# A decoder layer on eight cores: keys and queries stacked by way of a scratch in HBM, more warm-up products, and new call orders

**Profile.** The page is one execution under the profiler, slowest core; times in us unless marked ns, Lnnn a source line. Parts: engine busy times, 40 slices in busy tenths (PEclk is TensorE's granted clock), DMA queues, the critical chain, the costliest instruction groups (busy, mean ns, idle before and its releaser), DMA issues.

```text
span 258.9 us, 6223 instructions; the slowest of 8 cores (256.2 to 258.9 us)
## 1 busy us (share of the span) xinstructions
PE 243.1 (94%) x2092; PEld 218.3 (84%) x2092; DVE 165.5 (64%) x565; ACT 204.1 (79%) x764; POOL 85.2 (33%) x82
## 2 busy tenths in 40 slices
PE   6899999999999999999999999999999899987970
PEld 6888899899899899798987889889989599867960
DVE  1476625554446764766388726646867876998996
ACT  2768897577777989989699899789999699964531
POOL 7001631014032333235303432744335564643000
PEclk9799999999999999999999999999999999999996
DMA  5996604345025000023332002430013400100021
GB/s 120 331 320 197 203 3 130 70 114 159 1 53 153 3 1 3 0 101 88 94 71 81 4 1 65 105 80 0 4 41 91 105 13 1 42 3 0 3 79 42
DMA packets 11551, 19.23 MB, mean 74 GB/s; under 512 B 2304, under 2 KB 3072, under 8 KB 11520
## 3 DMA queue, kind: packets, MB, share of 16 engines
q1 hardware_dynamic: 11520, 18.83, 26.1%
HBM read 11.48 MB, written 1.05 MB: 48 GB/s over the span
## 4 chain that ended last, share of the span: by engine, by line
PE 71%; DVE 11%; ACT 7%; issue 5%; POOL 3%; DMA 2%; SPq 0%; ACTq 0%; DVEq 0%; POOLq 0%
PE bank_qk L347 13%; PE bank_y L352 12%; PE bank_scores L431 6%; PE bank_pt L347 6%; PE bank_hc L442 5%; PE bank_pt L525 4%; PE bank_hc L347 4%; PE bank_qk L363 3%; PE bank_qk L501 3%; PE bank_scores L516 3%; ACT e_sb L692 2%; PE bank_pv L542 2%; DMA pT<-in_weights 2%; ACT p_sb L746 2%; PE bank_pt L363 2%
## 5 line engine op out<-in xcount | busy, mean ns | idle before, releaser
L1116 POOL TENSOR_TENSOR p_sb<-p_sb,rsum 128x512 f32<-128x512 f32 x32 | 35.3, 1107 | 61.8 <-DVE rsum L958 61.7
L746 ACT ACTIVATE p_sb<-p_sb,negmax 128x128 f32<-128x128 f32 x128 | 49.7, 392 | 2.0 <-DVE negmax L951 1.6
L692 ACT ACTIVATE e_sb<-bank_scores,negmax 128x128 f32<-128x128 f32 x128 | 45.1, 386 | 4.3 <-DVE negmax L883 4.3
L1093 POOL TENSOR_TENSOR vn<-v_sb,rsum 128x512 f32<-128x512 f32 x16 | 17.7, 1106 | 77.2 <-DVE rsum L889 76.2
L951 DVE CUSTOM_DVE_ANT_0 p_sb<-bank_scores,tbias 128x128 f32<-128x128 f32 x128 | 29.2, 285 | 9.5 <-PE bank_pt L525 4.7
L692 ACT ACTIVATION_READ_ACCUMULATOR e_sb<-bank_scores,negmax 128x1 f32 x128 | 28.8, 225 | 0.0
L883 DVE TENSOR_REDUCE negmax<-bank_scores 128x8 f32<-128x1024 f32 x16 | 19.5, 1219 | 13.4 <-PE bank_scores L431 13.4
L746 ACT ACTIVATION_READ_ACCUMULATOR p_sb<-p_sb,negmax 128x1 f32 x128 | 24.3, 190 | 0.0
L753 ACT COPY pT<-bank_pt 128x512 f32<-128x512 f32 x28 | 16.4, 586 | 4.5 <-PE bank_pt L525 4.3
L352 PE MATMUL bank_y<-lw_hi,ctx_lo 128*128 128x256 f32 x64 | 18.8, 294 | 0.0
L431 PE MATMUL bank_scores<-q_sb,k_sb 64*128 64x128 f32 x256 | 18.6, 285 | 0.1
(11 more groups left out here) (220 smaller groups left out, 720.7 us busy)
## 6 DMA issues: line engine op xcount, KB each, us to landing
k_stack<-kz_hi SPq DMA_DIRECT2D x32, 64.0 KB, 2.0
q_stack<-q_hi SPq DMA_DIRECT2D x32, 64.0 KB, 2.0
x<-in_weights SPq DMA_DIRECT2D x6, 256.0 KB, 7.8
pT<-in_weights SPq DMA_DIRECT2D x5, 256.0 KB, 5.4
r_sb<-in_weights SPq DMA_DIRECT2D x5, 256.0 KB, 3.4
h_sb<-in_weights SPq DMA_DIRECT2D x4, 256.0 KB, 6.2
x_res<-in_x SPq DMA_DIRECT2D x4, 256.0 KB, 4.8
c_raw<-in_cT SPq DMA_DIRECT2D x4, 256.0 KB, 3.2
```

What stands on the lines that cost most here:

```text
L692: last = act.activation(e_sb[:, s, hh, b, :], SS[:, hh, s * T + b * P:s * T + (b + 1) * P], ACT.Exp, bias=negmax1[:, hh, s, b:b + 1], accu ...
L746: last = act.activation(p_sb[:, j % 2, h, :], p_sb[:, j % 2, h, :], ACT.Exp, scale=-1.0, bias=negmax2[:, j % 2, h:h + 1], accum_out=sums2[ ...
L1093: pool.tensor_tensor(vn[:, :, :].rearrange("p b (h d) -> p b h d", d=HD), v_sb[:, half, :, unit * D:(unit + 1) * D].rearrange("p b (h d) - ...
L1116: pool.tensor_tensor(p_sb[:, j % 2, :, :], p_sb[:, j % 2, :, :], rsum2[:, j % 2, :].unsqueeze(2).to_broadcast([P, REP, P]), ALU.mult)\
```

**Timings so far.**

| | before |
|---|---|
| median of three runs | 259.49 us (259.3 to 259.79) |
| the profiled execution, its own time | 260.71 us |
| its span (core 5), first to last instruction | 258.9 us |
| PE busy | 243.1 us (94%) |
| PEld, ACT, DVE, POOL busy | 84%, 79%, 64%, 33% |
| PE of the chain that ended last | 71% |
| PE's waits named by the profile, longest | 1.9 us for the first weights, 1.0 us for the ones, 0.9 us before scores_x(0), 0.7 us for h_lo |
| one issue of a stacking transfer on SyncE, median | 0.575 us |
| DMA share, in 6.5 to 19.5 us and in 40 to 80 us | 1.00 and 0.38 |

**Computes.**

```python
x = _layernorm(x + attn(x, ...))                # H=16, P=64
x = _layernorm(x + xattn(x, ctx, ctx, side, mask, Wq, Wk, Wv, Wo, tbw))
x = _layernorm(x + ffn(x, W_fc, W_proj))
# in xattn: H=16, G=4, D=16
q = (query @ Wq).reshape(B, S, H, D).transpose(0, 2, 1, 3)
k = (key @ Wk).reshape(B, S, G, D).transpose(0, 2, 1, 3)
scores = jnp.einsum('bhqd,bhkd->bhqk', q, jnp.repeat(k, 4, axis=1)) * SCALE
ct = jnp.cumsum(session_deltas, axis=1)
scores += time_bias_weight * jnp.log1p(abs(ct[:, :, None] - ct[:, None, :]))[:, None]
w = softmax(scores + mask)
```

**Modification.** Keys (and likewise queries) of a group are first written whole to a scratch tensor in HBM, the high part as soon as ScalarE has made it and the low part after VectorE has made it (2 transfers of 256 KB), and when both have landed three transfers of 256 KB read them back into the three row blocks of the stack. That is 10 transfers per group where there were 24, but 2.5 MB where there were 1.5 MB. The buffers that ScalarE overwrites for the next group are now free when the two writes have landed. The scores wait for the whole stacks and not for halves of them. There are 13 warm-up calls in place of 10, and all five lists of calls are put in a new order (SyncE's and the places of TensorE's that differ at the start and at the end are shown; ScalarE's, VectorE's and GpSimd's are reordered in the same manner, without new work).

```diff
-STACK_DMAS = 16 * 2 * TERMS
+STACK_DMAS = 16 * TERMS
+SENT_DMAS = 16 * 2
...
+        k_rows = nc.dram_tensor("k_rows", (GROUPS, 2, P, 2, T), F32, kind="Internal").ap()
+        q_rows = nc.dram_tensor("q_rows", (GROUPS, 2, P, DC, T), F32, kind="Internal").ap()
...
-            def stack_rows(dst, at, lo, hi, order, done):
+            def rows_sent(g, rows, lo, hi, rounded, made, done):
+                sp.wait_ge(rounded, g + 1)
+                sp.dma_start(rows[g, 1], hi.bitcast(F32)).then_inc(done, 16)
+                sp.wait_ge(made, g + 1)
+                sp.dma_start(rows[g, 0], lo.bitcast(F32)).then_inc(done, 16)
+
+            def rows_stacked(g, dst, rows, order, done):
+                sp.wait_ge(s2_mm, past(UNITS * g))
                 for n, part in enumerate(order):
-                    src = hi if part else lo
-                    sp.dma_start(dst[n * ROWS:(n + 1) * ROWS].bitcast(F32), src[at * ROWS:(at + 1) * ROWS].bitcast(F32)).then_inc(done, 16)
+                    sp.dma_start(dst[n * ROWS:(n + 1) * ROWS].bitcast(F32),
+                                 rows[g, part].rearrange("(b r) j t -> r b j t", r=ROWS)).then_inc(done, 16)
...
             def keys_stacked(g):
-                sp.wait_ge(kz_evac, g + 1)
-                sp.wait_ge(s2_mm, past(UNITS * g))
-                for t in range(DC):
-                    for kv in (2 * t, 2 * t + 1):
-                        stack_rows(k_stack[:, kv], kv, kz_lo, kz_hi, (1, 0, 1), k_stacked[t])
+                sp.wait_ge(k_sent, SENT_DMAS * (g + 1))
+                rows_stacked(g, k_stack, k_rows, (1, 0, 1), k_stacked)
...
-            first_in(); piece(0); piece(1); piece(2); piece(3); piece(4); value_bias_in(); piece(5); piece(6)
-            piece(7); piece(10); piece(8); piece(11); piece(9); constants_in(); piece(13); x_parts_in(1); piece(12)
-            piece(14); residual_in(0); side_in(); piece(18); piece(15); context_in(0); piece(20); piece(16); piece(22)
-            piece(17); x_parts_in(2); mask_in(0); keys_stacked(0); piece(19); residual_in(1); mask_in(2); piece(21)
-            mask_in(1); context_in(1); queries_stacked(0, 0); x_parts_in(3); piece(23); queries_stacked(0, 1)
...
+            first_in(); piece(0); piece(1); piece(2); piece(5); piece(3); value_bias_in(); piece(4); piece(7)
+            piece(6); piece(9); piece(15); mask_in(0); piece(8); piece(10); context_in(0); piece(11); piece(12)
+            constants_in(); x_parts_in(1); residual_in(0); piece(13); piece(16); side_in(); piece(20); piece(18)
+            piece(14); piece(17); piece(19); piece(21); keys_sent(0); piece(23); x_parts_in(2); keys_stacked(0)
+            context_in(1); queries_sent(0); x_parts_in(3); queries_stacked(0); residual_in(1); residual_in(2)
...
-                pe.wait_ge(k_stacked[t], STACK_DMAS * (g + 1))
-                pe.wait_ge(q_stacked[jp], STACK_DMAS * (g + 1))
+                pe.wait_ge(k_stacked, STACK_DMAS * (g + 1))
+                pe.wait_ge(q_stacked, STACK_DMAS * (g + 1))
...
-            keep_warm(10); qk_proj(0); qk_proj(1); v_proj(0); scores_self(0); qk_proj(2); qk_proj(3); v_proj(1)
-            qk_proj(4); scores_self(1); context_self(0); v_proj(2); qk_proj(5); qk_proj(6); scores_self(2); qk_proj(7)
-            context_self(1); v_proj(3); attn_out(0); values_and_times(0); context_self(2); scores_self(3); v_proj(4)
...
+            keep_warm(13); qk_proj(0); qk_proj(1); v_proj(0); scores_self(0); qk_proj(2); qk_proj(3); v_proj(1)
+            qk_proj(4); scores_self(1); context_self(0); v_proj(2); qk_proj(5); qk_proj(6); scores_self(2)
+            context_self(1); attn_out(0); v_proj(3); qk_proj(7); values_and_times(0); context_self(2); scores_self(3)
...
-            ffn_up(10); ffn_down(7); ffn_up(11); weights_T(30); weights_T(31); heads_out(3, 0); weighted_values(14)
-            weighted_values(15); heads_out(3, 1); ffn_down(8); ffn_down(9); ffn_down(10); x2_transposed(3)
...
+            weighted_values(12); weighted_values(13); weights_T(29); ffn_up(10); ffn_down(7); ffn_up(11)
+            weights_T(30); weights_T(31); heads_out(3, 0); weighted_values(14); weighted_values(15); ffn_down(8)
+            heads_out(3, 1); ffn_down(9); ffn_down(10); x2_transposed(3); ffn_down(11); ffn_up(12); ffn_up(13)
...
             def keys_copy(g):
                 act.wait_ge(kr_mm, g + 1)
-                for t in range(DC):
-                    act.wait_ge(k_stacked[t], past(STACK_DMAS * g))
+                act.wait_ge(k_sent, past(SENT_DMAS * g))
```

More of the change, by code:

```diff
@@ L191, in decoder_layer @@
         q2_mm, q2_part, q2_evac = sem("q2_mm"), sem("q2_part"), sem("q2_evac")
-        k_stacked, q_stacked = [sem(f"k_stacked{t}") for t in range(DC)], [sem(f"q_stacked{jp}") for jp in range(2)]
+        k_sent, k_stacked = sem("k_sent"), sem("k_stacked")
+        q_sent, q_stacked = sem("q_sent"), sem("q_stacked")
         s2_mm, s2_read, exp2 = sem("s2_mm"), sem("s2_read"), sem("exp2")
@@ L309, in stack_rows, with keys_sent @@
                 for n, part in enumerate(order):
-                    src = hi if part else lo
-                    sp.dma_start(dst[n * ROWS:(n + 1) * ROWS].bitcast(F32), src[at * ROWS:(at + 1) * ROWS].bitcast(F32)).then_inc(done, 16)
+                    sp.dma_start(dst[n * ROWS:(n + 1) * ROWS].bitcast(F32),
+                                 rows[g, part].rearrange("(b r) j t -> r b j t", r=ROWS)).then_inc(done, 16)
+            def keys_sent(g):
+                rows_sent(g, k_rows, kz_lo[:, :, :], kz_hi[:, :, :], kz_part, kz_evac, k_sent)
@@ new lines, in queries_sent, with queries_stacked @@
+            def queries_sent(g):
+                rows_sent(g, q_rows, q2_lo[:, :, :], q2_hi[:, :, :], q2_part, q2_evac, q_sent)
+            def queries_stacked(g):
+                sp.wait_ge(q_sent, SENT_DMAS * (g + 1))
+                rows_stacked(g, q_stack, q_rows, (0, 1, 1), q_stacked)
+            first_in(); piece(0); piece(1); piece(2); piece(5); piece(3); value_bias_in(); piece(4); piece(7)
+            piece(6); piece(9); piece(15); mask_in(0); piece(8); piece(10); context_in(0); piece(11); piece(12)
@@ new lines, in _ @@
+            constants_in(); x_parts_in(1); residual_in(0); piece(13); piece(16); side_in(); piece(20); piece(18)
+            piece(14); piece(17); piece(19); piece(21); keys_sent(0); piece(23); x_parts_in(2); keys_stacked(0)
+            context_in(1); queries_sent(0); x_parts_in(3); queries_stacked(0); residual_in(1); residual_in(2)
+            queries_sent(1); piece(22); context_in(2); mask_in(1); keys_sent(1); queries_stacked(1); keys_stacked(1)
+            keys_sent(2); mask_in(2); queries_sent(2); mask_in(3); context_in(3); queries_stacked(2); keys_stacked(2)
@@ L336, in _ @@
+            residual_in(3); keys_sent(3); keys_stacked(3); queries_sent(3); queries_stacked(3); result_out(0)
+            result_out(2); result_out(1); last_result_out(0); last_result_out(1)
             sp.wait_ge(out_stored[0], 16 * 2)
@@ new lines, in _ @@
+            qk_proj(4); scores_self(1); context_self(0); v_proj(2); qk_proj(5); qk_proj(6); scores_self(2)
+            context_self(1); attn_out(0); v_proj(3); qk_proj(7); values_and_times(0); context_self(2); scores_self(3)
+            v_proj(4); attn_out(1); qk_proj(8); qk_proj(9); attn_out(2); keys(0); context_self(3); scores_self(4)
+            v_proj(5); attn_out(3); qk_proj(10); qk_proj(11); qk_proj(12); scores_self(5); context_self(4)
+            x1_transposed(0); v_proj(6); qk_proj(13); qk_proj(14); attn_out(4); scores_self(6); context_self(5)
@@ L617, in _ @@
+            v_proj(7); qk_proj(15); queries(0); attn_out(5); scores_self(7); context_self(6); qk_proj(16); qk_proj(17)
+            attn_out(6); values_and_times(1); scores_x(0); scores_x(1); context_self(7); v_proj(8); scores_self(8)
+            v_proj(9); attn_out(7); weights_T(0); qk_proj(18); scores_x(2); qk_proj(19); v_proj(10); x1_transposed(1)
             weights_T(1); scores_x(3); qk_proj(20); scores_self(9); context_self(8); weights_T(2); queries(1)
             qk_proj(21); attn_out(8); scores_x(4); scores_x(5); weights_T(3); qk_proj(22); scores_self(10)
-            weighted_values(0); weighted_values(1); context_self(9); v_proj(11); weights_T(4); heads_out(0, 0)
+            weighted_values(0); weighted_values(1); context_self(9); v_proj(11); heads_out(0, 0); weights_T(4)
@@ L622, in _ @@
             scores_self(12); weights_T(7); attn_out(11); weighted_values(2); weighted_values(3); values_and_times(2)
[L623 to L636, removed]
@@ L642, in _ @@
-            ffn_down(15)
+            scores_x(8); heads_out(0, 1); scores_x(9); qk_proj(26); qk_proj(27); keys(2); scores_x(10); weights_T(8)
+            x1_transposed(2); x2_transposed(0); scores_x(11); v_proj(13); weights_T(9); scores_x(12); v_proj(14)
+            context_self(12); weights_T(10); qk_proj(28); weights_T(11); scores_x(13); ffn_up(0); scores_self(13)
```

(112 more changed lines are left out.)

90 lines of the change are left out of this document (removed).

**After the run.** New time over old: 1.0258, so slower.

The changed kernel takes 266.93 us (median of 5 runs, 264.86 to 268.11) where the kernel before takes 259.49 us: a ratio of 1.0258, 95% interval 1.0221 to 1.0295. It is slower by some 7 us.

What follows compares the result with a forecast made beforehand. The prediction took TensorE to bound the kernel and summed 259.5 - 1.1 (start) - 0.5 (stacks) + 0.2 (end) = 258.1 us, range 256.5 to 260.1 us.

Steps and rivals of the forecast that it cites:

- The stacks come 2 us earlier, worth 0.5 us: Stack filling: near 7 us instead of 8.9 us, taking away most of the wait before the first cross scores, 0.5 us gained.
- The 0.9 us: Wait of TensorE before the first cross scores, 0.9 us, most of which earlier stacks were to take away.
- The strongest way to a slower kernel: Late weights ScalarE splits, first queries' round trip meeting other loads, warm-up gain waited away: 261.0 us; slower had chance 0.23.
- The warm-up, minus 1.1 us: Start: three more warm-up calls keep the clock at its upper level; 1.1 of 1.75 us kept as gain.
- The end, plus 0.2 us: End: ffn_down(8) covers 0.5 us before the last heads_out but delays the last residual by up to 0.9 us: plus 0.2 us.
- What the bound said: Whole kernel: TensorE bounds it, idle 15.8 us over the span; stacking pays only where TensorE waits for it.

**Why the prediction was wrong.**

The prediction was 258.1 us, a gain; the kernel takes 266.93 us, ratio 1.0258, well outside the range that ended at 260.1 us. The main cause: keys and queries now reach TensorE's stacks by a write, a wait for its landing and three reads behind it, and TensorE waits for the whole stack; and the new lists put the transfer of a mask, which VectorE takes up long before it is used, behind those writes. On the slowest core TensorE waits 2.0 us for the one and 2.9 us for the other, and its clock falls behind both. With the scratch put alone into the kernel before the ratio is 1.039. With nothing but the masks of groups 2 and 3 issued earlier in the changed kernel it falls from 1.026 to 1.013, and with one of three read-backs left out as well the kernel takes 261.5 and 262.7 us beside 260.3.

- **The stacks come 2 us earlier, worth 0.5 us. This is the step that failed first.** It priced the new way at 7 us: 2.0 us for a write, three issues and 3.2 us for the reads, from transfers of the same size. On the slowest core the write took 2.9 us and the reads 7.0 us from first issue to last landing, 9.9 us in all. The landing times were taken from single transfers; three in a row, with other transfers in the queue, land 5.6 us after their issue in the median. Worse, the step compared whole stacks, 8.9 us against 7, where the reader did not wait for the whole: the old way was cut in halves with a semaphore each, and the first product needed only the first half. On the same core that half was there near 77.2 us before, with no wait, and the whole stack near 81.5 us after, with a wait of 2.04 us. That all three reads behind one semaphore are what makes it late is worked out from these times; no run reads the halves back one by one.
- **Where the old wait stood.** The 0.9 us that the prediction, and the table ahead of it, place before the first cross scores of all, scores_x(0), stood at 204.5 us, before the first cross scores of group 3. Before scores_x(0) the kernel before has no wait on any of the eight cores. So the half microsecond to be won was looked for in the wrong place, and the kernel had nothing to give there. Nor was anything won at 204.5 us: the same wait is 1.5 us on the slowest core of the changed kernel.
- **The lists were not followed.** Nothing in the sum stood for the new place of the mask of group 3 behind group 2's query writes. Unit 14's weights waited 1.65 to 2.92 us for it on seven of eight cores. The strongest way to a slower kernel was named as late weights at the start and a late first stack; the second half of it was right, and its 261.0 us was too small, as it knew neither the mask nor the clock.
- **The clock falls after a wait.** The prediction used this for the warm-up and forgot it for every other wait. In the slowest core two waits of 2.0 and 2.9 us are followed by stretches at 0.50 that cost 1.7 us each: 8.4 of its 8.7 us of loss against its own span before (257.3 us). The Trainium skill, "TensorE: Matmul & The Clock Gate", Part 1, says that the clock is set by how busy TensorE has been. The trace of the slowest core agrees: behind the first wait, from 84 to 88 us, the granted clock is 0.67 where the kernel before has 1.00. Not every such wait brought it: on another core one of 2.2 us at the same place left it at 1.00.
- **The warm-up, minus 1.1 us.** The clock did stay at its upper level on all eight cores, but there was little to win: in the profiled execution of before one core of eight, the slowest, had fallen. With the longer warm-up alone the kernel before had a ratio of 1.0025 (0.9977 to 1.0074). The price was read from the slowest core of one execution and booked as if every execution had it.
- **The end, plus 0.2 us.** Here nothing was lost. On core 1, which shows the end undisturbed by clock, TensorE is busy for 18.2 of the 20 us from 226 to 246 us before, and 18.8 after.
- **What the bound said.** That TensorE has few gaps was right, and it should have been read as a warning: this kernel's full list had no slack that would swallow a late transfer, and so the change had more to lose than to win.

What stays open: 1.2 and 1.3 us of the loss on two cores of the profiled execution, why the reads of group 0, three or two, take longer than those of group 3, and why the clock falls behind some waits of about 2 us and not behind others.

**What to carry to other kernels.**

A way through HBM is two landings in a row, and its time is that of its last transfer in the traffic that will be there, not the sum of the best ones; time it as one thing before the lists are built on it. Compare two ways by when the reader gets the first part it needs, not by when the whole is there. Whoever moves a transfer in an engine's list should ask what stands behind it in the reader's list: a mask that is first used 44 us later stopped four engines. On a kernel that keeps TensorE busy on eight cores, count a new wait of about 2 us nearly twice, once for itself and once for the clock: at the two places the clock fell with 7 of 13 waits of 1.2 to 2.9 us, and the time is that of the slowest core.

**What the runs showed of the hardware that was not expected.**

- Issuing a 256 KB transfer to or from the scratch takes SyncE 0.30 to 0.44 us in most cases, and one of 64 KB from SBUF to SBUF 0.575 us. Single issues take more, on the slowest core up to 1.40 us for a write to the scratch; what holds them no run takes apart.
- The same three read-backs of 256 KB have medians from 4.2 to 5.1 us to landing on different cores of one execution. The Trainium skill, "DMA: Bandwidth & Descriptors", section "Latency and other measured facts", says that lighter HBM load makes the fixed cost smaller; what load there was from the neighbours no run here shows.
- The Trainium skill, "DMA: Bandwidth & Descriptors", section "Measured", advises for loads from HBM to batch them into large transfers. The trace agrees for the reads alone: 768 KB in 7.0 us where twelve issues and a landing come to an estimated 8.9 us (12 x 0.575 + 2.0). The Trainium skill, "DMA: Bandwidth & Descriptors", section "Two DMAs through the same engine are not ordered", says that a dependent transfer has to wait for the semaphore of the first; the kernel does, and that wait is 2.9 of the 9.9 us.
- A wait of about 2 us may or may not be followed by half clock: before scores_x(0) cores 0, 2, 3 and 5 waited 1.21, 2.04, 2.29 and 1.75 us and fell to 0.50, cores 7 and 6 waited 1.53 and 2.23 us and did not. This alone spreads the cores by 1.7 us per wait, and the metric takes the slowest.
- A mask of 128 KB, one row of HBM of 1 KB read for all 128 partitions, lands later than a load of twice the size: in the kernel before after 4.6 to 6.3 us in the median of a core, a context of 256 KB after 3.2 to 4.1 us.
